# The gate and the other half of a feed-forward made in three passes from split weights and rows, and GpSimd splits the rows

## Chip, cores and metric

The kernel runs on one core of a Trainium2 chip. The metric is the time of one execution on the device, in microseconds.

## What is computed

A stack of blocks over `x` of 8 sequences, 512 tokens each, 128 wide. The change touches the second of them, a local transformer of six layers, each with an attention over windows of 32 tokens and a feed-forward. The feed-forward of one layer, cut from the reference:

```python
def ffn_layer(x, g, bln, W1, b1, W2, b2):      # x shifted: half of the width is the token before
    mu = x.mean(-1, keepdims=True)
    var = ((x - mu) ** 2).mean(-1, keepdims=True)
    xn = (x - mu) / jnp.sqrt(var + 1e-05) * g + bln
    hg = xn @ W1 + b1                          # W1 is 128 x 682
    a, gate = jnp.split(hg, 2, -1)             # 341 columns each
    return a * jax.nn.gelu(gate, approximate=False) @ W2 + b2
for i in range(DEPTH):                         # DEPTH is 6
    x = attn_layer(shift_tokens(x), ...) + x
    x = ffn_layer(shift_tokens(x), ...) + x
```

All of it is float32.

## The kernel before

The program is a row of phases with a barrier of all engines between them: the delta rule, the local transformer (`local_transformer_phase`), and behind it three attention phases and three mixtures of experts. In the local transformer every engine has its program written out by hand, with semaphores between them. The rows `xn`, `y_hat` and the hidden values lie transposed, 128 features on the partitions and 512 tokens of one sequence along the row.

The work goes by tiles of 128 tokens: 6 layers x 8 sequences x 4 tiles are 192 tiles. Each engine runs the loop `for k in range(-2, ALL + 8)` and does in one round pieces of several tiles: the scores of tile k, the projections of V for tile k + 1 and of Q and K for tile k + 2, and what follows them. `t` is the tile's place in its sequence, 0 to 3. The feed-forward of a sequence is strewn over the rounds of the next two: the turn into rows and the statistics at t = 1, normalising (`ffn_normalise`, then `scale_norm`, both on ScalarE) at t = 2, the gate product on TensorE (`ffn_gate`) and the GELU on ScalarE at t = 3, the other half (`ffn_a`) and the product of both at t = 0 of the next round of four, and the way back (`ffn_out`) at t = 1.

TensorE's order within a round is: scores (L1205, L1212), V and half of QK (L1184 to L1186), the turn of the attended values (L1273), the other half of QK, the turn of the probabilities (L1249), two turns of normed Q and K (L1262), the weighing of values (L1288) around the output projection (L1300), and last the piece of feed-forward of this round. The second turn at L1262 waits for VectorE's `products` (L1605) of tile k + 2. VectorE's order is: centre the scores (L1585, L1588), which waits for the scores; `normalise` for the two halves (L1595), which waits for GpSimd's `rotate` (L1526) and `invert_norms` (L1532, L1534) of the round before; `products` for two halves (L1605, four operations); then sums, divisions and the feed-forward's pieces. GpSimd does `rotate` of both halves, which waits for `products`, and then `invert_norms` of both.

The projections of V, Q and K are already made in three passes: the weights and the rows are each split in two float32r parts (`hi`, the value rounded by the copy, and `lo`, what is left), and hi x hi, lo x hi and hi x lo are added in PSUM. The feed-forward's products are plain float32.

In the code below `HCH` are the three chunks of the 341 hidden columns (128, 128 and 85), and `seq(key, n)` and `tile(key, m)` give the value that a semaphore has once that step is done for sequence n or tile m.

Of the kernel before, what the change touches and what calls it, by code (L numbers as in the profile page):

```python
# [8 lines left out]
F32 = mybir.dt.float32  # L9
F32R = mybir.dt.float32r  # L10
BF16 = mybir.dt.bfloat16
I32 = mybir.dt.int32
ALU = mybir.AluOpType
# [3 lines left out]
P = 128  # L17
SEQS = 8
TOKENS = 512
# [5 lines left out]
class Phase:  # L25
# [6 lines left out]
    def sb(self, name, shape, dtype=F32):  # L32
        return self.ctx.enter_context(self.nc.sbuf_tensor(f"{self.name}_{name}", shape, dtype))
# [956 lines left out]
def local_transformer_phase(nc, g, name, w):  # L990
# [7 lines left out]
    HIDDEN = 341  # L998
# [10 lines left out]
    FFN_TURN, FFN_BACK, FFN_HIDDEN, FFN_OUT = (6, 7), 6, (6, 7, 3), 3  # L1009

    def body(ph):
        sb = ph.sb
# [4 lines left out]
        w1 = sb("w1", [P, 2 * HIDDEN])  # L1017
# [26 lines left out]
        y_tok = sb("y_tok", [P, TOKENS])  # L1044
# [2 lines left out]
        var_eps = sb("var_eps", [P, TILES])  # L1047
        rstd = sb("rstd", [P, TILES])
        shift = sb("shift", [P, TILES])
        y_hat = sb("y_hat", [P, TOKENS])  # L1050
        xn = sb("xn", [P, TOKENS])
        gates = sb("gates", [P, 3, TOKENS])
        table_pick = sb("table_pick", [P, 3])
        bank = ph.ps("bank", [P, 8, TOKENS])

# [5 lines left out]
        per_seq = {"ffn_turned": 1, "ffn_back": 1, "gate_done": 3, "a_done": 3, "w2_done": 1,  # L1061
                   "ys_hi_ready": 1, "y_tok_ready": 1, "xn_ready": 1, "gelu_done": 3,
                   "stats_ready": 1, "aggregated": 1, "var_ready": 1, "y_hat_ready": 1, "shift_ready": 1, "prod_ready": 3, "seq_done": 1,
                   "ys_ready": 1, "rstd_ready": 1}
        q = {k: ph.sem(k) for k in (*per_tile, *per_seq)}
        consts_loaded, wqkv_loaded, wo_loaded, ffn_loaded = (ph.sem(k) for k in ("consts_loaded", "wqkv_loaded", "wo_loaded", "ffn_loaded"))
        vals_loaded = [ph.sem(f"vals_loaded{i}") for i in range(2)]
        split_hi, split_lo = ph.sem("split_hi"), ph.sem("split_lo")
        masks_ready, tables_ready, pads_ready = ph.sem("masks_ready"), ph.sem("tables_ready"), ph.sem("pads_ready")
        CONST_LOADS, FFN_LOADS = 16 * 4, 16 * 11  # L1070
        PE_MADE = ("scores_done", "v_projected", "qk_projected", "probs_turned", "qk_turned", "out_turned", "pv_done", "wo_done",
# [1 line left out]
        ACT_MADE = ("exp_done", "v_copied", "squared", "probs_t_ready", "qkt_copied", "out_copied", "ys_hi_ready", "y_tok_ready", "y_hat_ready", "xn_ready", "gelu_done")  # L1073
        DVE_MADE = ("max_ready", "centred", "qk_normed", "products_ready", "norms_ready", "sums_inverted", "att_ready", "y_added",
                    "stats_ready", "aggregated", "var_ready", "shift_ready", "prod_ready", "seq_done")
        POOL_MADE = ("rotated", "norms_guarded", "inv_norms_ready", "ys_ready", "rstd_ready")

        def credit(eng, made):

# [8 lines left out]
        def seq(key, n, k=None):  # L1088

            c = per_seq[key]  # L1090
            return (n + 2) * c + (c if k is None else k)
# [9 lines left out]
        def is_seq(n):  # L1101
            return 0 <= n < RUNS
# [11 lines left out]
        with nc.Block() as block:  # L1114
# [62 lines left out]
            def _(pe):  # L1177
# [141 lines left out]
                def ffn_back(n, k):  # L1319
# [3 lines left out]
                        last = nc.tensor.transpose(bank[:, FFN_BACK, t * P:(t + 1) * P], y_hat[:, t * P:(t + 1) * P], g.ident[:])  # L1323
                    last.then_inc(q["ffn_back"], 1)

                def ffn_gate(n, k):
                    pe.wait_ge(q["xn_ready"], seq("xn_ready", n))
                    pe.wait_ge(ffn_loaded, FFN_LOADS * (n // SEQS + 1))
                    after_qk(k)
                    pe.wait_ge(q["seq_done"], seq("seq_done", n - 1))  # L1330
                    for i, (h0, hn) in enumerate(HCH):
                        nc.tensor.matmul(bank[0:hn, FFN_HIDDEN[i], :], w1[:, HIDDEN + h0:HIDDEN + h0 + hn], xn[:], start=True, stop=True).then_inc(q["gate_done"], 1)

                def ffn_a(n, k):
                    after_qk(k)
                    for i, (h0, hn) in enumerate(HCH):
                        pe.wait_ge(q["gelu_done"], seq("gelu_done", n, i + 1))
                        nc.tensor.matmul(bank[0:hn, FFN_HIDDEN[i], :], w1[:, h0:h0 + hn], xn[:], start=True, stop=True).then_inc(q["a_done"], 1)

                def ffn_out(n, k):  # L1340
                    pe.wait_ge(q["prod_ready"], seq("prod_ready", n))
# [4 lines left out]
                for k in range(-2, ALL + 8):  # L1346
                    n, t = k // TILES, k % TILES
# [33 lines left out]
            def _(act):  # L1381
# [54 lines left out]

                def copy_turned(n):
                    act.wait_ge(q["ffn_turned"], seq("ffn_turned", n))
                    act.wait_ge(q["y_hat_ready"], seq("y_hat_ready", n - 1))
                    for odd in range(2):  # L1440
                        last = nc.scalar.copy(y_tok[:].rearrange("p (t a d) -> p t a d", a=2, d=HD)[:, :, odd, :],
                                              bank[:, FFN_TURN[odd], 0:TILES * HD].rearrange("p (t d) -> p t d", d=HD))
                    last.then_inc(q["y_tok_ready"], 1)

                def ffn_normalise(n):
                    act.wait_ge(q["shift_ready"], seq("shift_ready", n))
                    act.wait_ge(q["ffn_back"], seq("ffn_back", n - 1))
                    for t in range(TILES):
                        cols = slice(t * P, (t + 1) * P)
                        last = nc.scalar.activation(y_hat[:, cols], y_tok[:, cols], ACT.Identity, bias=shift[:, t:t + 1], scale=rstd[:, t:t + 1])  # L1450
                    last.then_inc(q["y_hat_ready"], 1)

                def scale_norm(n):
                    act.wait_ge(ffn_loaded, FFN_LOADS * (n // SEQS + 1))
                    act.wait_ge(q["ffn_back"], seq("ffn_back", n))
                    act.wait_ge(q["a_done"], seq("a_done", n - 1))
                    nc.scalar.activation(xn[:], bank[:, FFN_BACK, :], ACT.Identity, bias=ln[:, 1:2], scale=ln[:, 0:1]).then_inc(q["xn_ready"], 1)

                def gelus(n):
# [44 lines left out]
            @block.gpsimd  # L1504
            def _(pool):
                norm.gpsimd(pool)
                nc.gpsimd.memset(k_t[:, :, 0:BACK], 0.0)
                nc.gpsimd.memset(v_tile[:].rearrange("p a c d -> p (a c) d")[:, :, HD:HD + 1], 1.0)
                nc.gpsimd.memset(vals[:, :, 0].rearrange("p a h d -> p a (h d)"), 0.0).then_inc(pads_ready, 1)
                credit(pool, POOL_MADE)  # L1510

                def read_sequence(n):

                    s = n % SEQS
                    pool.wait_ge(q["ys_hi_ready"], seq("ys_hi_ready", n))
                    nc.gpsimd.tensor_tensor(ys_lo[0:HD, n % 2, :], g.XHP[0:HD, s, 1:], ys_hi[0:HD, n % 2, :].bitcast(F32), ALU.subtract)
                    nc.gpsimd.tensor_tensor(ys_lo[HD:P, n % 2, :], g.XHP[HD:P, s, 0:TOKENS], ys_hi[HD:P, n % 2, :].bitcast(F32),  # L1517
                                            ALU.subtract).then_inc(q["ys_ready"], 1)
                    pool.wait_ge(q["ys_ready"], seq("ys_ready", n))

                def rotate(m, a):

                    pool.wait_ge(q["products_ready"], tile("products_ready", m, a + 1))
                    for half in range(2):
                        to, of = slice(32 * half, 32 * half + 32), slice(32 - 32 * half, 64 - 32 * half)
                        last = nc.gpsimd.tensor_tensor(of_heads(rot, a)[:, :, to], of_heads(rot, a)[:, :, to], of_heads(sines, a)[:, :, of], ALU.add)  # L1526
                    last.then_inc(q["rotated"], 1)

                def invert_norms(m, a):
                    cols = slice(a * HEADS, (a + 1) * HEADS)  # L1530
                    pool.wait_ge(q["norms_ready"], tile("norms_ready", m, a + 1))
                    nc.gpsimd.tensor_scalar(norm2c[:, cols], norm2[:, cols], 1e-24, None, ALU.max).then_inc(q["norms_guarded"], 1)  # L1532
                    pool.wait_ge(q["norms_guarded"], tile("norms_guarded", m, a + 1))
                    nc.gpsimd.tensor_tensor(inv_norm[:, cols], norm2c[:, cols], g.minus_half[:, cols], ALU.pow).then_inc(q["inv_norms_ready"], 1)  # L1534

                def invert_deviation(n):
                    pool.wait_ge(q["var_ready"], seq("var_ready", n))
                    nc.gpsimd.tensor_tensor(rstd[:], var_eps[:], g.minus_half[:, 0:TILES], ALU.pow).then_inc(q["rstd_ready"], 1)

                read_sequence(0)  # L1540
                read_sequence(1)
                for k in range(-2, ALL + 8):
                    n, t = k // TILES, k % TILES
                    if t == 2 and is_seq(n - 1):
                        invert_deviation(n - 1)
                    if is_tile(k + 2):
                        rotate(k + 2, 0)
                        rotate(k + 2, 1)
                    if t == 1 and k > 4 and is_seq(n + 1):
                        pool.wait_ge(q["rotated"], tile("rotated", k + 2))  # L1550
                        read_sequence(n + 1)
                    if is_tile(k + 2):
                        invert_norms(k + 2, 0)
                        invert_norms(k + 2, 1)
# [726 lines left out]
```

## Time and profile before

| | us |
|---|---|
| median of 3 runs | 4835.25 (4828.43 to 4840.26) |
| the profiled execution | 4829.31 |
| its span, first to last instruction | 4827.3 |
| TensorE busy with matmuls | 4203.5 (87%) |
| VectorE busy | 3623.3 (75%) |
| GpSimd busy | 2848.6 (59%) |
| ScalarE busy | 2544.5 (53%) |

Busy times are shares of the span and overlap. L1332 is line 1332 of the kernel. A matmul of float32 operands stands in the trace as two instructions, so three products are six rows. Ends of matmuls are modelled, so that the distance from start to start tells what one costs in a row of many.

### The profile page before, as it was taken

The numbers are of one execution on the slowest core, as the hardware profiler recorded it, in microseconds if no ns is written. First come the engines' busy times: TensorE is split into PE (matmuls) and PEld (weight loads), VectorE is DVE, ScalarE is ACT, GpSimd is POOL, SyncE is SP. The second block draws the span as 40 slices with busy tenths as digits, with TensorE's granted clock in tenths as the row PEclk, the third lists the DMA queues.
The fourth block names the chain that finished last, engine by engine and source line by source line (L and its number), as shares of the span: only waits on it lengthen the run. The fifth ranks groups of instructions, "written<-read, shape, count | busy, mean of one in ns | idle before, by whom it ended". The sixth has DMA issues, their size and how long they took to land. (4 is left out here: it accounts for less than half of the span.)

```text
span 4827.3 us, 167150 instructions
## 1 busy us (share of the span) xinstructions
PE 4203.5 (87%) x70698; PEld 3372.8 (70%) x70890; DVE 3623.3 (75%) x5894; ACT 2544.5 (53%) x3896; POOL 2848.6 (59%) x2141
## 2 busy tenths in 40 slices
PE   6997899999999999999999999999997749658667
PEld 5885677777777777777777777777775338548447
DVE  4445888888888888888888888888885564564554
ACT  2232455656566555665566655566554316546435
POOL 2123777777777777777776777767773037516025
PEclk9677999999999999999999999999999869868878
DMA  0001222233222322222222222222221021222022
GB/s 25 0 0 37 77 63 64 62 80 75 64 62 63 91 64 64 70 80 67 63 65 80 73 64 62 68 69 68 64 64 43 1 59 48 70 60 55 13 63 75
DMA packets 214198, 281.51 MB, mean 58 GB/s; under 512 B 58878, under 2 KB 103716, under 8 KB 212740
## 3 DMA queue, kind: packets, MB, share of 16 engines
q1 hardware_dynamic: 203972, 251.85, 20.1%
q0 software_dynamic: 9536, 19.55, 1.5%
q8 instruction: 545, 8.93, 0.8%
q14 instruction: 145, 1.19, 0.1%
HBM read 54.88 MB, written 18.28 MB: 15 GB/s over the span
## 5 line engine op out<-in xcount | busy, mean ns | idle before, releaser
L1526 POOL TENSOR_TENSOR local_rot<-local_rot,local_sines 128x512 f32<-128x512 f32 x768 | 955.1, 1277 | 825.6 <-DVE local_sines L1605 825.6
L1534 POOL TENSOR_TENSOR local_inv_norm<-local_norm2c,minus_half 128x16 f32<-128x16 f32 x384 | 1127.0, 2935 | 31.9
L1413 ACT COPY local_v_tile<-local_bank 128x1024 f32<-128x1024 f32 x192 | 195.1, 1016 | 714.5 <-PE local_bank L1186 707.9
L1184 PE MATMUL local_bank<-local_wqkv_hi,local_ys_hi 128*128 128x512 f32 x1152 | 491.0, 426 | 22.9 <-POOL local_ys_lo L1517 10.4
L1262 PE MATMUL local_bank<-ident,local_normed 128*128 128x128 f32 x3072 | 405.2, 275 | 91.6 <-DVE local_sines L1605 81.3
L1595 DVE TENSOR_TENSOR local_normed<-local_rot,local_inv_norm 128x1024 f32<-128x1024 f32 x384 | 455.2, 1217 | 32.4 <-issue 26.0
L1605 DVE TENSOR_TENSOR local_rot<-local_bank,local_table 128x1024 f32<-128x1024 f32 x384 | 466.2, 1214 | 8.1 <-issue 7.0
L1605 DVE TENSOR_TENSOR local_sines<-local_bank,local_table 128x1024 f32<-128x1024 f32 x384 | 465.4, 1212 | 0.0
L1610 DVE TENSOR_REDUCE local_norm<-local_squares 128x16 f32<-128x1024 f32 x384 | 463.5, 1207 | 0.0
L1185 PE MATMUL local_bank<-local_wqkv_lo,local_ys_hi 128*128 128x512 f32 x1152 | 454.1, 394 | 0.0
L1186 PE MATMUL local_bank<-local_wqkv_hi,local_ys_lo 128*128 128x512 f32 x1152 | 452.5, 393 | 0.0
L1585 DVE TENSOR_REDUCE local_top<-local_bank 128x16 f32<-128x1024 f32 x192 | 234.7, 1222 | 274.3 <-PE local_bank L1212 274.3
L1262 PEld LDWEIGHTS local_bank<-ident,local_normed 128*128 128x128 f32 x3072 | 339.5, 141 | 133.2 <-issue 121.0
L1300 PE MATMUL local_bank<-local_att_t,local_wo 128*128 128x128 f32 x3072 | 396.6, 282 | 2.3 <-ACT local_att_t L1435 1.3
L1418 ACT ACTIVATE local_squares<-local_bank 128x1024 f32<-128x1024 f32 x384 | 392.6, 1023 | 9.2 <-PE local_bank L1186 6.7
L1300 PEld LDWEIGHTS local_bank<-local_att_t,local_wo 128*128 128x128 f32 x3072 | 359.7, 192 | 20.3 <-ACT local_att_t L1435 1.5
L1288 PE MATMUL local_bank<-local_vals,local_probs_t 64*32 64x65 f32 x24576 | 337.7, 225 | 3.5 <-issue 1.6
L1212 PEld LDWEIGHTS local_bank<-local_k_t,local_q_t 64*32 64x32 f32 x24576 | 257.4, 105 | 104.4 <-issue 103.9
L1288 PEld LDWEIGHTS local_bank<-local_vals,local_probs_t 64*32 64x32 f32 x24576 | 271.3, 106 | 62.7 <-issue 38.5
L1212 PE MATMUL local_bank<-local_k_t,local_q_t 64*32 64x64 f32 x24576 | 292.2, 226 | 18.5 <-issue 18.2
L1620 DVE TENSOR_TENSOR local_att<-local_bank,local_inv_sum 128x512 f32<-128x512 f32 x384 | 265.4, 691 | 13.1
L1184 PEld LDWEIGHTS local_bank<-local_wqkv_hi,local_ys_hi 128*128 128x128 f32 x1152 | 217.4, 189 | 78.3 <-issue 25.5
(420 smaller groups left out, 9050.3 us busy)
## 6 DMA issues: line engine op xcount, KB each, us to landing
local_vals<-local_v_tile SPq DMA_DIRECT2D x1152, 130.0 KB
local_vals<-local_v_tile SPq DMA_DIRECT2D x672, 65.0 KB
local_stage<-in_L_ffn_Wqkv SPq DMA_DIRECT2D x6, 1536.0 KB, 7.7
moe_w<-y_rows SPq DMA_DIRECT2D x32, 256.0 KB, 5.1
moe_w<-in_L_ffn_W SPq DMA_DIRECT2D x3, 2048.0 KB, 9.6
x_rows<-moe_rows SPq DMA_DIRECT2D x12, 512.0 KB, 3.9
local_wo<-in_L_ffn_Wo SPq DMA_DIRECT2D x6, 512.0 KB, 8.6
moe_taken<-x_rows,moe_take POOLq DMA_INDIRECT x149, 2.6
```

The lines of the kernel that those rows point to most:

```text
L1184: nc.tensor.matmul(out, hi, wqkv_hi[:, d0:d1], start=True, stop=False)
L1185: nc.tensor.matmul(out, hi, wqkv_lo[:, d0:d1], start=False, stop=False)
L1186: return nc.tensor.matmul(out, lo, wqkv_hi[:, d0:d1], start=False, stop=True)
L1212: last = nc.tensor.matmul(bank[b * BLOCK:(b + 1) * BLOCK, SCORES[odd], c * WIN:(c + 1) * WIN], q_t[rows, c, b * BLOCK:(b + 1) * BLOCK], k_ ...
L1262: last = nc.tensor.transpose(bank[:, QK_TURN[a][j // 4], j % 4 * P:(j % 4 + 1) * P], normed[:, (8 * a + j) * P:(8 * a + j + 1) * P], g.ide ...
L1288: last = nc.tensor.matmul(bank[b * BLOCK:(b + 1) * BLOCK, WEIGHED[i][odd], j * (HD + 1):(j + 1) * (HD + 1)], probs_t[rows, c, b * BLOCK:(b ...
L1300: last = nc.tensor.matmul(bank[:, WO_BANK, 0:P], wo[:, c, :], att_t[:, c, :], start=(c == 0), stop=(c == CH - 1))
L1526: last = nc.gpsimd.tensor_tensor(of_heads(rot, a)[:, :, to], of_heads(rot, a)[:, :, to], of_heads(sines, a)[:, :, of], ALU.add)
L1534: nc.gpsimd.tensor_tensor(inv_norm[:, cols], norm2c[:, cols], g.minus_half[:, cols], ALU.pow).then_inc(q["inv_norms_ready"], 1)
L1595: nc.vector.tensor_tensor(of_heads(normed, a), of_heads(rot, a), inv_norm[:, a * HEADS:(a + 1) * HEADS].unsqueeze(2).to_broadcast([P, HEAD ...
L1605: last = nc.vector.tensor_tensor(of_heads(out, a), src, table[:, m % TILES, row, :].unsqueeze(1).to_broadcast([P, HEADS, HD]), ALU.mult)
L1610: nc.vector.tensor_reduce(norm2[:, cols], of_heads(squares, a), AX, ALU.add).then_inc(q["norms_ready"], 1)
```

## The change

`ffn_gate` and `ffn_a` make each product from three float32r matmuls instead of one float32 matmul. ScalarE copies the 128x682 weights of a layer into `w1_hi` ahead of `xn` in `scale_norm` of the layer's first sequence. GpSimd gets a new step `split_rows` at t = 3, behind `rotate` and ahead of `invert_norms`: once per layer it makes `w1_lo`, and for every sequence `xn_hi` (a copy) and `xn_lo` (a subtraction). TensorE's gate now waits for `xn_split`. To make room, `xn` lies in the buffer of `y_tok`, and `y_hat` in the first part of `gates`.

```diff
-        y_hat = sb("y_hat", [P, TOKENS])
-        xn = sb("xn", [P, TOKENS])
+        xn = y_tok
+        w1_hi, w1_lo = (sb(n, [P, 2 * HIDDEN], F32R) for n in ("w1_hi", "w1_lo"))
+        xn_hi, xn_lo = (sb(n, [P, TOKENS], F32R) for n in ("xn_hi", "xn_lo"))
         gates = sb("gates", [P, 3, TOKENS])
+        y_hat = gates[:, 0, :]
...
+                def hidden(out, h0, hn):
+
+                    cols = slice(h0, h0 + hn)
+                    nc.tensor.matmul(out, w1_hi[:, cols], xn_hi[:], start=True, stop=False)
+                    nc.tensor.matmul(out, w1_lo[:, cols], xn_hi[:], start=False, stop=False)
+                    return nc.tensor.matmul(out, w1_hi[:, cols], xn_lo[:], start=False, stop=True)
+
                 def ffn_gate(n, k):
-                    pe.wait_ge(q["xn_ready"], seq("xn_ready", n))
-                    pe.wait_ge(ffn_loaded, FFN_LOADS * (n // SEQS + 1))
+                    pe.wait_ge(q["xn_split"], seq("xn_split", n))
+                    pe.wait_ge(w1_lo_ready, n // SEQS + 1)
                     after_qk(k)
                     pe.wait_ge(q["seq_done"], seq("seq_done", n - 1))
                     for i, (h0, hn) in enumerate(HCH):
-                        nc.tensor.matmul(bank[0:hn, FFN_HIDDEN[i], :], w1[:, HIDDEN + h0:HIDDEN + h0 + hn], xn[:], start=True, stop=True).then_inc(q["gate_done"], 1)
+                        hidden(bank[0:hn, FFN_HIDDEN[i], :], HIDDEN + h0, hn).then_inc(q["gate_done"], 1)
...
-                        nc.tensor.matmul(bank[0:hn, FFN_HIDDEN[i], :], w1[:, h0:h0 + hn], xn[:], start=True, stop=True).then_inc(q["a_done"], 1)
+                        hidden(bank[0:hn, FFN_HIDDEN[i], :], h0, hn).then_inc(q["a_done"], 1)
...
                 def copy_turned(n):
                     act.wait_ge(q["ffn_turned"], seq("ffn_turned", n))
-                    act.wait_ge(q["y_hat_ready"], seq("y_hat_ready", n - 1))
+                    act.wait_ge(q["xn_split"], seq("xn_split", n - 1))
...
                 def ffn_normalise(n):
                     act.wait_ge(q["shift_ready"], seq("shift_ready", n))
-                    act.wait_ge(q["ffn_back"], seq("ffn_back", n - 1))
+                    act.wait_ge(q["w2_done"], seq("w2_done", n - 1))
...
                     act.wait_ge(q["a_done"], seq("a_done", n - 1))
+                    if n % SEQS == 0:
+                        nc.scalar.copy(w1_hi[:], w1[:]).then_inc(w1_hi_ready, 1)
                     nc.scalar.activation(xn[:], bank[:, FFN_BACK, :], ACT.Identity, bias=ln[:, 1:2], scale=ln[:, 0:1]).then_inc(q["xn_ready"], 1)
...
+                def split_rows(n):
+
+                    if n % SEQS == 0:
+                        pool.wait_ge(w1_hi_ready, n // SEQS + 1)
+                        nc.gpsimd.tensor_tensor(w1_lo[:], w1[:], w1_hi[:].bitcast(F32), ALU.subtract).then_inc(w1_lo_ready, 1)
+                    pool.wait_ge(q["xn_ready"], seq("xn_ready", n))
+                    nc.gpsimd.tensor_copy(xn_hi[:], xn[:]).then_inc(q["xn_hi_ready"], 1)
+                    pool.wait_ge(q["xn_hi_ready"], seq("xn_hi_ready", n))
+                    nc.gpsimd.tensor_tensor(xn_lo[:], xn[:], xn_hi[:].bitcast(F32), ALU.subtract).then_inc(q["xn_split"], 1)
+
...
                         rotate(k + 2, 0)
                         rotate(k + 2, 1)
+                    if t == 3 and is_seq(n - 1):
+                        split_rows(n - 1)
                     if t == 1 and k > 4 and is_seq(n + 1):
```

On GpSimd, in the round t = 3 of a sequence that is not the first of its layer, this stands before the change (from `rotate` on; `local_norm` is the sums of squares):

```order
L1526 TENSOR_TENSOR local_rot<-local_rot,local_sines 128x16x32 x4
L1532 TENSOR_SCALAR local_norm2c<-local_norm 128x16
L1534 TENSOR_TENSOR local_inv_norm<-local_norm2c,minus_half 128x16
L1532 TENSOR_SCALAR local_norm2c<-local_norm 128x16
L1534 TENSOR_TENSOR local_inv_norm<-local_norm2c,minus_half 128x16
```

And with the change (`local_y_tok` is now also `xn`):

```order
L1538 TENSOR_TENSOR local_rot<-local_rot,local_sines 128x16x32 x4
L1558 CAST local_xn_hi<-local_y_tok 128x512
L1560 TENSOR_TENSOR local_xn_lo<-local_y_tok,local_xn_hi 128x512
L1544 TENSOR_SCALAR local_norm2c<-local_norm 128x16
L1546 TENSOR_TENSOR local_inv_norm<-local_norm2c,minus_half 128x16
L1544 TENSOR_SCALAR local_norm2c<-local_norm 128x16
L1546 TENSOR_TENSOR local_inv_norm<-local_norm2c,minus_half 128x16
```

Two instructions stand behind the four of `rotate` and ahead of the norms; in the first sequence of a layer a subtraction of 128x682 (`local_w_lo`) stands ahead of the two.

On TensorE, at the end of the same round, before the change (the output projection, the values, the gate, and the scores of the next round):

```order
L1300 MATMUL local_bank<-local_att_t,local_wo 128x128 x8
L1288 MATMUL local_bank<-local_vals,local_probs_t 32x65 x32
L1332 MATMUL local_bank<-local_xn,local_w 128x512 x2
L1332 MATMUL local_bank<-local_xn,local_w 85x512
L1205 MATMUL local_bank<-local_band,local_ident 128x512 x2
```

And with the change:

```order
L1303 MATMUL local_bank<-local_att_t,local_wo 128x128 x8
L1291 MATMUL local_bank<-local_vals,local_probs_t 32x65 x32
L1332 MATMUL local_bank<-local_xn_hi,local_w_hi 128x512
L1333 MATMUL local_bank<-local_xn_hi,local_w_lo 128x512
L1334 MATMUL local_bank<-local_xn_lo,local_w_hi 128x512
L1332 MATMUL local_bank<-local_xn_hi,local_w_hi 128x512
L1333 MATMUL local_bank<-local_xn_hi,local_w_lo 128x512
L1334 MATMUL local_bank<-local_xn_lo,local_w_hi 128x512
L1332 MATMUL local_bank<-local_xn_hi,local_w_hi 85x512
L1333 MATMUL local_bank<-local_xn_hi,local_w_lo 85x512
L1334 MATMUL local_bank<-local_xn_lo,local_w_hi 85x512
L1208 MATMUL local_bank<-local_band,local_ident 128x512 x2
```

The three products of the gate are nine matmuls, at the same place: behind all the attention's work of the round and ahead of the next scores. The same holds for `ffn_a` one round later.

## Rows read from the trace of the kernel before

**Rows 1.** Busy time by stretch: us, then each engine busy (instructions), granted clock, DMA.

```profile
1600.00:2100.00 500.00, 474.63 (x9920) 373.32 (x9949) 438.28 (x560) 304.10 (x370) 366.09 (x263) 1.00 0.26 66
```

**Rows 2.** Who waited for whom, 1000 to 3000 us: total, times, longest.

```profile
PE local_bank L1262 <- DVE local_sines L1605: 44.6, 116, 1.2
```

**Rows 3.** Timeline of TensorE, rounds t = 3 and t = 0: start, duration, work, [idle before].

```profile
2016.88 1.06 PE L1262 MATMUL local_bank<-ident,local_normed 128*128 128x128 f32 x8 [0.20 <-DVE local_sines L1605]
...
2021.44 2.84 PE L1332 MATMUL local_bank<-local_xn,local_w 128*128 128x512 f32 x6
2024.33 0.38 PE L1205 MATMUL local_bank<-local_band,local_ident 128*128 128x512 bf16 x1
...
2026.06 0.50 PE L1184 MATMUL local_bank<-local_wqkv_hi,local_ys_hi 128*128 128x512 f32 x1
2026.40 0.40 PE L1185 MATMUL local_bank<-local_wqkv_lo,local_ys_hi 128*128 128x512 f32 x1
...
2028.95 1.04 PE L1273 MATMUL local_bank<-ident,local_att 128*128 128x128 f32 x8
...
2037.88 2.84 PE L1338 MATMUL local_bank<-local_xn,local_w 128*128 128x512 f32 x6
2040.78 0.38 PE L1205 MATMUL local_bank<-local_band,local_ident 128*128 128x512 bf16 x1
```

**Rows 4.** Timeline of VectorE in the same rounds.

```profile
2015.52 1.21 DVE L1605 TENSOR_TENSOR local_sines<-local_bank,local_table 128x1024 f32<-128x1024 f32 x1
...
2026.16 1.22 DVE L1585 TENSOR_REDUCE local_top<-local_bank 128x16 f32<-128x1024 f32 x1 [3.04 <-PE local_bank L1212]
...
2028.56 2.35 DVE L1595 TENSOR_TENSOR local_normed<-local_rot,local_inv_norm 128x1024 f32<-128x1024 f32 x2
...
2039.48 2.10 DVE L1649 SCALAR_TENSOR_TENSOR local_gates<-local_bank,local_b,local_gates 128x512 f32<-128x512 f32 x3
2042.61 1.23 DVE L1585 TENSOR_REDUCE local_top<-local_bank 128x16 f32<-128x1024 f32 x1 [1.03 <-PE local_bank L1212]
```

**Rows 5.** Timeline of GpSimd in the round t = 3.

```profile
2016.81 4.99 POOL L1526 TENSOR_TENSOR local_rot<-local_rot,local_sines 128x512 f32<-128x512 f32 x4 [3.74 <-DVE local_sines L1605]
2021.73 0.29 POOL L1532 TENSOR_SCALAR local_norm2c<-local_norm 128x16 f32<-128x16 f32 x1
2022.10 2.93 POOL L1534 TENSOR_TENSOR local_inv_norm<-local_norm2c,minus_half 128x16 f32<-128x16 f32 x1
...
2025.35 2.93 POOL L1534 TENSOR_TENSOR local_inv_norm<-local_norm2c,minus_half 128x16 f32<-128x16 f32 x1
```

**Rows 6.** Groups of GpSimd's instructions: busy, mean ns of one | idle before.

```profile
L1517 POOL TENSOR_TENSOR local_ys_lo<-XH,local_ys_hi 64x512 fp32r<-64x512 f32 x48 | 56.3, 1174 | 2.8
...
L2023 POOL TENSOR_TENSOR delta_wkbd<-delta_wkb,delta_e_dec 128x512 f32<-128x512 f32 x8 | 8.3, 1043 | 0.0
...
L1509 POOL MEMSET local_vals<- 128x1040 f32 x1 | 1.0, 964 | 0.0
```

**Rows 7.** Timeline of ScalarE: `xn` at t = 2, V's copy of the next round.

```profile
2007.92 0.78 ACT L1457 ACTIVATE local_xn<-local_bank,local_ln 128x512 f32<-128x512 f32 x1 [0.86 <-issue]
2011.32 1.02 ACT L1413 COPY local_v_tile<-local_bank 128x1024 f32<-128x1024 f32 x1 [2.62 <-PE local_bank L1186]
```

**Rows 8.** Timeline of TensorE at three idle stretches near and in the phase's end.

```profile
3284.37 0.68 PE L1212 MATMUL local_bank<-local_k_t,local_q_t 64*32 64x64 f32 x43 [1.91 <-issue]
...
3682.75 1.97 PE L1249 MATMUL local_bank<-ident,local_scores 128*128 128x128 f32 x8 [2.64 <-ACT local_scores L1406]
...
3713.04 4.70 PE L1332 MATMUL local_bank<-local_xn,local_w 128*128 128x512 f32 x6 [0.92 <-ACT local_xn L1457]
```

**Rows 9.** Busy time by stretch behind these; the clock is third from the end.

```profile
3285.00:3288.00 3.00, 3.00 (x18) 2.35 (x15) 2.88 (x3) 1.33 (x2) 1.26 (x1) 1.00 0.02 5
...
3684.00:3686.00 2.00, 0.81 (x13) 0.43 (x19) 0.00 (x0) 1.23 (x2) 0.00 (x0) 0.50 0.00 0
...
3712.00:3716.00 4.00, 3.08 (x5) 1.42 (x5) 0.00 (x0) 2.95 (x4) 0.00 (x0) 0.50 0.02 4
```

More of the change, by code:

```diff
@@ L1063, in body @@
                    "stats_ready": 1, "aggregated": 1, "var_ready": 1, "y_hat_ready": 1, "shift_ready": 1, "prod_ready": 3, "seq_done": 1,
-                   "ys_ready": 1, "rstd_ready": 1}
+                   "ys_ready": 1, "rstd_ready": 1, "xn_hi_ready": 1, "xn_split": 1}
         q = {k: ph.sem(k) for k in (*per_tile, *per_seq)}
@@ L1068, in body @@
         split_hi, split_lo = ph.sem("split_hi"), ph.sem("split_lo")
+        w1_hi_ready, w1_lo_ready = ph.sem("w1_hi_ready"), ph.sem("w1_lo_ready")
         masks_ready, tables_ready, pads_ready = ph.sem("masks_ready"), ph.sem("tables_ready"), ph.sem("pads_ready")
@@ L1075, in body @@
                     "stats_ready", "aggregated", "var_ready", "shift_ready", "prod_ready", "seq_done")
-        POOL_MADE = ("rotated", "norms_guarded", "inv_norms_ready", "ys_ready", "rstd_ready")
+        POOL_MADE = ("rotated", "norms_guarded", "inv_norms_ready", "ys_ready", "rstd_ready", "xn_hi_ready", "xn_split")
         def credit(eng, made):
```

## Prediction

> **What bounds the kernel now.** First the busy time by stretch: in the middle of the local transformer TensorE is busy 474.6 of 500 us at a granted clock of 1.00, the full 2.4 GHz [rows 1]. An engine busy 95% of a stretch that runs in rounds is either the bound or close behind one, so the next view is who waited for whom: TensorE waits before its second turn (L1262) for VectorE's `products`, 116 times in 2000 us, 44.6 us in all [rows 2]. That is once a round, and mostly short. The timelines show why. At t = 3 VectorE ends the first half of `products` at 2016.73 (2015.52 + 1.21) [rows 4] and TensorE starts the turn at 2016.88 [rows 3]. From there TensorE works without a gap through values, output projection, gate (2021.44), scores, and VectorE stands idle for 3.04 us until the scores are there at 2026.16 [rows 4]; then VectorE goes through four operations and the two of the first product, and TensorE, which makes its projections meanwhile, waits for it again. So the round is one loop that passes through both engines: `products` -> TensorE's second turn to scores -> VectorE's centring to `products`. The feed-forward's piece stands in TensorE's half of the loop, with no slack. A microsecond taken off it, or put ahead of it, is a microsecond of the round.
>
> **What the three passes give.** A gate of float32 costs 2.89 us from its start to the next instruction (2021.44 to 2024.33), and `ffn_a` 2.90 (2037.88 to 2040.78) [rows 3]. Passes of the new kind and shape are in the trace: twelve of them, the same hi, lo, hi pattern with 512 columns, take 2026.06 to 2028.95, 2.89 us, the first 0.34 and the other eleven 0.232 each [rows 3]. Nine are 0.34 + 8 x 0.232 = 2.19 us. So each group gets 0.70 us shorter, 1.40 per sequence. At t = 0 VectorE has its own work before it centres: it ends its three products at 2041.58 (2039.48 + 2.10) and waits 1.03 us for the scores [rows 4]; 0.70 of it goes, 0.33 is left, so the saving passes through. Nothing hides it, and nothing but this is gained.
>
> **What GpSimd's split costs.** `xn` is there early (ScalarE ends it at 2008.70 [rows 7]), and GpSimd stands idle for 3.74 us ahead of `rotate` [rows 5]. But the order puts the split behind `rotate`, and `rotate` starts at the same event as TensorE's turn, the end of `products` at 2016.73. TensorE needs 4.71 us from there to the gate. GpSimd starts at 2016.81 and is free for the next instruction at 2021.73 [rows 5], 5.00 us from the event. Then come the copy (c), a wait for itself (0.08: the small operation ends at 2022.02, the next starts at 2022.10 [rows 5]), the subtraction (s), and the release of TensorE (0.12, after the 0.15 from VectorE to the turn above). The gate waits W = 5.00 + c + 0.08 + s + 0.12 - 4.71 = 0.49 + c + s.
>
> s: the same operation on half of the partitions takes 1.174 us; `rotate`'s additions, 4.99 us for four, are 1.25 each; a multiply of the same size takes 1.043 [rows 5, 6]. I take 1.17, with 1.04 and 1.25 as bounds. c: no copy of GpSimd is in the trace. Below it stands a memset, 964 ns for 1040 elements, 0.47 us for 512, which reads nothing; above it the multiply that reads a tile and a small operand, 1.04 [rows 6]. A copy with one input is nearer to the memset: 0.65. So W = 2.31 us, with 2.00 and 2.78 as ends. The Trainium skill (GPSIMD Engine Reference, Engine selection and the cycle accounting ahead of it) sends elementwise work to VectorE, about twice as fast with two inputs, and gives 769 ns for a tight loop over 512 elements; with that as c W would be 2.43 and the sum 6 us more.
>
> Per sequence the loop gets W - 1.40 = 0.91 us longer. 46 of the 48 sequences have their gate inside the rounds: 42 us. In the first sequence of each layer the subtraction of 128x682 is ahead of the split, 1.17 x 682 / 512 + 0.08 = 1.64 us, and 6 times that is 10 us. The last two gates stand behind the last tile, where TensorE waits for `xn` anyway, 0.92 us in the row at 3713.04 [rows 8]; there c + 0.08 + s + 0.12 - 1.40 = 0.62 us are added twice, 1 us.
>
> **What lies beside other work.** `invert_norms` moves back by c + 0.08 + s = 1.90 us. Its second power ends at 2028.28 [rows 5] and VectorE's second `normalise` needs it near 2029.7 (the middle of the pair at 2028.56 [rows 4]), 1.4 us of slack; and VectorE is itself W - 0.70 = 1.61 us later, so 0.3 of the slack goes. Without that cover up to 1.9 us per sequence would be added. ScalarE's copy of the weights costs under the 1.02 us of a copy of 128x1024, six times, against 2.62 us of idle time before V's copy [rows 7]: nothing. The GELUs start later with the gate, and what follows on ScalarE is later with it. The new waits for buffers (`xn_split` of the sequence before at t = 1, `w2_done` at t = 2) are for steps some rounds back: nothing. No DMA is added or moved.
>
> **What the wait does to TensorE's clock.** An idle stretch of 2.31 us has no like inside the rounds of this phase, where the clock stays at 1.00. At the phase's end there is one of 2.64 us ahead of the row at 3682.75: the clock is 0.50 (1.2 GHz) behind it and eight turns take 1.97 us [rows 8, 9] where 1.06 is usual [rows 3]. One of 1.91 us ahead of 3284.37 left it at 1.00 [rows 8, 9]. 2.31 lies between; in the first sequences of a layer it is 3.95. I take it that seven in ten waits end in a fall. The price of one: a float32 gate at 0.50 takes 4.70 us, not 2.84 [rows 3, 8, 9], a factor of 1.65, so the new gate would lose 1.4 us; where the fall comes later, it hits the scores, which lose less. I take 1.2 us, with 1.6 as upper end: 0.7 x 46 x 1.2 = 39 us. The Trainium skill (TensorE: Matmul & The Clock Gate, "Why this matters for your kernels") warns of this: idle gaps between bursts of matmuls bring the lower clock back. The trace agrees, by the 2.64 us row.
>
> **Sum.** 42 + 10 + 1 + 39 = 92 us. The profiled execution took 4829.3; with 92 it is 4921. The median of the runs shown is 5.9 us above that execution, so the forecast for the median is 4927 us, 1.9% slower.
>
> **The rivals.**
> - *The gate waits, but the clock holds.* For it speaks the idle stretch of 1.91 us without a fall [rows 8, 9]; against it the one of 2.64 us. Then 53 us are added: 4888.
> - *The split is ready before TensorE comes, and the kernel is faster.* The mechanism: TensorE's gate finds `xn_split` done, or nearly, and the 1.40 us are kept. It decides at W = 1.40, c + s = 0.91 us. With no wait at all the gain is 46 x 1.40 = 64 us: 4771. Against it: the cheapest two-input row of this width is 1.04 alone [rows 6], and the copy comes on top. The idle 3.74 us of GpSimd are ahead of `rotate` and the order doesn't use them.
> - *The passes do not get cheaper here*, or the slack of the norms fails. Against the first speak twelve passes of the same pattern in 2.89 us [rows 3], against the second 1.4 us of slack. Together with a clock that stays down longer than one gate this gives 4990 or more.
> - *It doesn't do what it says*, the loop having slack that I missed, so that gain and loss both vanish: 4835. Against it, the wait of every round [rows 2].
>
> **How the numbers follow.** Forecast 0.68; clock holds 0.19; above 4985 0.05; no change 0.03; faster 0.05. With the lower ends (c 0.47, s 1.04, no fall) it is 28 + 9 + 1 = 38 us, 4873; with the upper ends (W 2.78, nine falls in ten at 1.6) 63 + 10 + 2 + 66 = 141 us, 4976. The range is 4873 to 4976, and leaves out the faster and same cases and part of the worst. About 0.3% (15 us) is what a measurement of this kernel can tell from no change. Faster by more 0.05, within 0.03, slower 0.92.
>
> **What the new profile would show.** The gate's first matmul with about 2.3 us of idle time, released by GpSimd's subtraction into `xn_lo`, in each of 46 sequences, and about 4 us in six of them. Nine passes from start to next in 2.2 us, where the clock is full. `ffn_a` without a wait. GpSimd's copy at 0.5 to 1.0 us and its subtraction at 1.0 to 1.25. VectorE's wait for the scores behind the gate longer by 1.6 us (from 3.04), behind `ffn_a` shorter by 0.7 (from 1.03), and no wait of `normalise` for the powers. A granted clock below 1.00 in most stretches around the gate. I am wrong if the gate's wait is under 1.4 us, if the rounds that hold it don't grow by W - 0.70, or if the clock stays at 1.00 throughout.

## The result and the profile after

| | us |
|---|---|
| before, median | 4835.77 (4824.91 to 4843.23) |
| with the change, median | 4948.99 (4937.53 to 4957.0) |
| ratio | 1.0234 (95%: 1.022 to 1.0248) |
| profiled execution's span | 4935.8 |

The kernel is 2.3% slower, 113 us. The forecast was 4927, 92 us more, with a range to 4976: sign and range held, and 22 us were missing.

Busy time of the engines, from the page of after:

```profile
PE 4192.1 (85%) x70986; PEld 3431.2 (70%) x71178; DVE 3620.2 (73%) x5894; ACT 2548.6 (52%) x3902; POOL 2944.3 (60%) x2243
```

Nothing in these shares looks bad: TensorE even has less to do (4192.1 us against 4203.5), GpSimd 96 us more. The cost is in the waits. Who waited for whom, 600 to 3700 us, after (total, times, longest):

```profile
DVE local_top L1609 <- PE local_bank L1215: 369.8, 131, 8.7
...
PE local_bank L1332 <- POOL local_xn_lo L1560: 106.5, 45, 3.8
```

The second row is new: the gate waits for GpSimd's subtraction, 45 times in this stretch, and up to 3.8 us in the first sequence of a layer. The first row is what follows from it: in the same stretch of the kernel before, VectorE's wait for the scores is

```profile
DVE local_top L1585 <- PE local_bank L1212: 264.9, 135, 3.6
```

105 us less. The wait is handed on to the other engine of the loop, as [rows 2, 4] have it, but that 105 equals the 106.5 above is chance. Counted by round, VectorE's wait for the scores grows by 132 us behind the rounds t = 3 (the gate's waits and a slower TensorE, less what the gate saves), and falls by 16 us behind the rounds t = 0, where `ffn_a` is shorter. GpSimd's timeline, after, in a round t = 3:

```profile
1996.71 4.97 POOL L1538 TENSOR_TENSOR local_rot<-local_rot,local_sines 128x512 f32<-128x512 f32 x4 [3.76 <-DVE local_sines L1629]
2001.62 0.61 POOL L1558 CAST local_xn_hi<-local_y_tok 128x512 fp32r<-128x512 f32 x1
2002.31 1.26 POOL L1560 TENSOR_TENSOR local_xn_lo<-local_y_tok,local_xn_hi 128x512 fp32r<-128x512 f32 x1
```

It is [rows 5] with two instructions behind `rotate`; the 3.76 us of idle time ahead of it are still there. TensorE in the same round (the first pass, the last, and the band's product behind them):

```profile
2003.63 0.50 PE L1332 MATMUL local_bank<-local_xn_hi,local_w_hi 128*128 128x512 f32 x1 [2.23 <-POOL local_xn_lo L1560]
2003.97 0.52 PE L1333 MATMUL local_bank<-local_xn_hi,local_w_lo 128*128 128x512 f32 x1
2004.28 0.63 PE L1334 MATMUL local_bank<-local_xn_lo,local_w_hi 128*128 128x512 f32 x1
...
2006.84 0.63 PE L1334 MATMUL local_bank<-local_xn_lo,local_w_hi 128*85 128x512 f32 x1
2007.61 0.38 PE L1208 MATMUL local_bank<-local_band,local_ident 128*128 128x512 bf16 x1
```

The first pass runs at full speed, the second takes 0.31 us from start to start, and from the third on each takes 0.43 us in place of 0.23: the clock fell just behind the wait. One sequence earlier the wait was as long and it did not fall:

```profile
1936.66 0.50 PE L1332 MATMUL local_bank<-local_xn_hi,local_w_hi 128*128 128x512 f32 x1 [2.25 <-POOL local_xn_lo L1560]
...
1938.62 0.39 PE L1334 MATMUL local_bank<-local_xn_lo,local_w_hi 128*85 128x512 f32 x1
1939.08 0.38 PE L1208 MATMUL local_bank<-local_band,local_ident 128*128 128x512 bf16 x1
```

2.42 us from the first pass to the band's product here, 3.98 there. Busy time by stretch of both (granted clock third from the end) says the same, 1.00 and 0.76:

```profile
1935.00:1939.00 4.00, 2.34 (x9) 1.62 (x11) 1.00 (x3) 1.26 (x2) 3.84 (x4) 1.00 0.16 37
2002.00:2006.00 4.00, 2.37 (x7) 1.76 (x8) 0.98 (x3) 0.69 (x1) 3.83 (x4) 0.76 0.14 33
```

VectorE's wait for the scores behind this slow gate, which was 3.04 us in [rows 4]:

```profile
2009.45 1.23 DVE L1609 TENSOR_REDUCE local_top<-local_bank 128x16 f32<-128x1024 f32 x1 [6.43 <-PE local_bank L1215]
```

**A ruler for the rounds.** The whole span is too coarse to see where time goes, so I cut the local transformer at the band's product, from one to the next. Each kind has 47 or 48 rounds, and 46 of those at t = 3 hold a gate; the gate is the last work of a t = 3 round, `ffn_a` of a t = 0 round. Median lengths, us:

| round | t = 0 | t = 1 | t = 2 | t = 3 | sum of all |
|---|---|---|---|---|---|
| before | 16.45 | 16.95 | 15.94 | 16.67 | 3180.9 |
| after | 15.99 | 16.95 | 15.89 | 19.83 | 3294.7 |

The difference of the sums is 113.8 us, where the two profiled spans differ by 108.5 and the medians by 113: all of the loss lies here. t = 3 gives +132.1, t = 0 -19.2 and the other two +0.9. Counted in the trace, the clock fell behind 27 of the 46 waits that lie in the rounds: behind all six of the first sequences of a layer (3.4 to 3.8 us long), and behind 21 of the other forty (1.6 to 2.3 us).

### The profile page after: what moved, and what is told of

It is laid out like the page before. It is cut to its first block and busy times, and to the rows that moved or that the text cites. A ratio compares the mean times of both kernels' runs of the same rounds, so it can differ in the third digit from the quotient of the medians.

```text
span 4935.8 us, 167836 instructions
## 1 busy us (share of the span) xinstructions
PE 4192.1 (85%) x70986; PEld 3431.2 (70%) x71178; DVE 3620.2 (73%) x5894; ACT 2548.6 (52%) x3902; POOL 2944.3 (60%) x2243
## 5 line engine op out<-in xcount | busy, mean ns | idle before, releaser
L1187 PE MATMUL local_bank<-local_wqkv_hi,local_ys_hi 128*128 128x512 f32 x1152 | 490.8, 426 | 24.6 <-POOL local_ys_lo L1529 10.4
L1619 DVE TENSOR_TENSOR local_normed<-local_rot,local_inv_norm 128x1024 f32<-128x1024 f32 x384 | 454.9, 1217 | 30.3 <-issue 23.7
L1187 PEld LDWEIGHTS local_bank<-local_wqkv_hi,local_ys_hi 128*128 128x128 f32 x1152 | 217.2, 189 | 77.9 <-issue 26.0
```

The costliest lines, as they stand in the source:

```text
L1187: nc.tensor.matmul(out, hi, wqkv_hi[:, d0:d1], start=True, stop=False)
L1619: nc.vector.tensor_tensor(of_heads(normed, a), of_heads(rot, a), inv_norm[:, a * HEADS:(a + 1) * HEADS].unsqueeze(2).to_broadcast([P, HEAD ...
```

## The experiments

They were timed in two batches, each against the kernel before on the same chip: median 4831.1 in the first (`split_ahead`, `a_only`, `busy_wait`, `act_hi`), 4833.2 in the second. Line numbers shift by a few between the kernels.

**1. `split_ahead`: the same split, one place earlier.**

```diff
+                    if t == 3 and is_seq(n - 1):
+                        split_rows(n - 1)
                     if is_tile(k + 2):
                         rotate(k + 2, 0)
                         rotate(k + 2, 1)
-                    if t == 3 and is_seq(n - 1):
-                        split_rows(n - 1)
```

> GpSimd's split stands ahead of rotate, in the 3.74 us in which GpSimd waits for products; all else as in the changed kernel. Theory (the wait behind rotate costs 112 us and the clock's falls 40 us, and each group of nine passes saves 0.47 us): the gate's wait is gone, no falls of the clock in the rounds, 4835 - 92 x 0.47 = 4792 us. Rival 1 (a group saves 0.70 us, as the prediction had it): 4771 us. Rival 2 (the time goes to the passes themselves or to GpSimd's extra work, not to the place of the split): stays near 4949 us.

Measured: 4816.1 (4811.0 to 4824.56), ratio 0.9969 (0.9959 to 0.9979). The gate's wait is gone and the clock falls behind no gate (one fall near 600 us, ahead of the first gate, is in every trace, that of before too). So the place of the two instructions, and not the three passes, made the change slow. But it is 24 us short of 4792: against the kernel before it gains 15 us, not 43. The rounds say where: t = 0 is 15.98 as hoped, t = 3 is 16.63, hardly shorter than 16.67. GpSimd and VectorE of this kernel in a t = 3 round:

```profile
2603.82 0.93 POOL L1558 CAST local_xn_hi<-local_y_tok 128x512 fp32r<-128x512 f32 x1
2604.83 2.15 POOL L1560 TENSOR_TENSOR local_xn_lo<-local_y_tok,local_xn_hi 128x512 fp32r<-128x512 f32 x1
```

```profile
2603.06 2.76 DVE L1619 TENSOR_TENSOR local_normed<-local_rot,local_inv_norm 128x1024 f32<-128x1024 f32 x2
```

Copy and subtraction now run beside VectorE's `normalise`, and both grow: 0.93 for 0.61, 2.15 for 1.26, and 2.76 for the pair that takes 2.35 in [rows 4]. `normalise` is in the loop, so its 0.4 us eat most of the 0.47 that the shorter gate gives. The group of `normalise`, here and after (busy, mean ns of one):

```profile
L1619 DVE TENSOR_TENSOR local_normed<-local_rot,local_inv_norm 128x1024 f32<-128x1024 f32 x384 | 484.4, 1294 | 30.8 <-issue 24.0 <-POOL local_inv_norm L1546 6.4
```

```profile
L1619 DVE TENSOR_TENSOR local_normed<-local_rot,local_inv_norm 128x1024 f32<-128x1024 f32 x384 | 454.9, 1217 | 30.3 <-issue 23.7
```

The Trainium skill (SBUF, Who interferes with whom) has a rule for this: a VectorE instruction with two inputs in SBUF and a GpSimd instruction that reads SBUF hold each other up. By that rule, the trace agrees: `normalise` has `rot` and `inv_norm` as inputs, both in SBUF, and goes from 1217 to 1294 ns. It made a prediction that could be tried, in experiment 7.

**2. `a_only`: only `ffn_a` in three passes.** The gate stays a float32 product from `xn` and waits for nothing new; `ffn_a`, a round later, waits for `xn_split`. GpSimd's split stays behind `rotate`.

```diff
                 def ffn_gate(n, k):
-                    pe.wait_ge(q["xn_split"], seq("xn_split", n))
-                    pe.wait_ge(w1_lo_ready, n // SEQS + 1)
+                    pe.wait_ge(q["xn_ready"], seq("xn_ready", n))
+                    pe.wait_ge(ffn_loaded, FFN_LOADS * (n // SEQS + 1))
...
                 def ffn_a(n, k):
+                    pe.wait_ge(q["xn_split"], seq("xn_split", n))
+                    pe.wait_ge(w1_lo_ready, n // SEQS + 1)
```

> One part alone: the gate is made in float32 from xn as before and doesn't wait for the split; ffn_a, a round later, is made in three passes. Theory: no wait, one group of 0.47 us saved in 46 sequences, 22 us, 4813 us. Rival 1 (0.70 us per group): 4803 us. Rival 2 (the split costs by delaying the powers behind it, not by the gate's wait): above 4835 us, up to 4835 + 46 x 1.9 = 4922 us.

Measured: 4847.76 (4839.96 to 4861.51), ratio 1.003 (1.002 to 1.004), 17 us slower where 22 or 32 us of gain were expected. The second rival holds, at a small price. (The profiled execution is 14 us above this median.) Group of `normalise`, and the waits in 600 to 3700 us:

```profile
L1621 DVE TENSOR_TENSOR local_normed<-local_rot,local_inv_norm 128x1024 f32<-128x1024 f32 x384 | 459.1, 1219 | 62.7 <-issue 38.8 <-POOL local_inv_norm L1548 23.7
```

```profile
PE local_bank L1265 <- DVE local_sines L1631: 105.1, 175, 4.3
```

VectorE idles 62.7 us ahead of `normalise` in place of 30.3 after. TensorE's wait for the second turn also grows, to 105.1 us from 71.2 before. The powers that the split delays by 1.9 us are late as soon as the gate's own wait doesn't cover them, and `normalise` waits. In the median round t = 0 this takes the whole saving (16.53 against 16.45 before), and in the six first sequences of a layer it costs 4 us each; there TensorE idles 3.2 to 3.3 us before the second turn, and behind five of the six the clock fell. So there are two separate costs of the place behind `rotate`: the gate's wait, and this one hidden under it.

**3 and 4. `busy_wait` and `busy_wait_short`: TensorE is kept busy through the wait.** Matmuls of an identity into a bank that the gate then overwrites stand ahead of the wait for `xn_split`, 19 (34 in the first sequence of a layer); in the short form 10 and 17.

```diff
+                    for _ in range(17 if n % SEQS == 0 else 10):
+                        nc.tensor.matmul(bank[:, FFN_HIDDEN[0], 0:P], g.ident[:], g.ident[:], start=True, stop=True)
+                    pe.wait_ge(q["xn_split"], seq("xn_split", n))
+                    pe.wait_ge(w1_lo_ready, n // SEQS + 1)
```

> The changed kernel, with 19 matmuls of 128 columns (34 in a layer's first sequence) put in the gate's wait, into a bank that the gate then overwrites; they should end just before the split does. Theory (40 of the 109 us are the lower clock after the idle stretch): the wait stays, the clock stays at 1.00 in the rounds, 4949 - 40 = 4909 us. Rival (the falls cost nothing that counts, or do not come from the idle stretch): 4949 us or, if the extra matmuls end late, more.

Measured: 5007.7 (5005.09 to 5009.83), ratio 1.0363 (1.0349 to 1.0376). I had sized the filler wrongly: each of these float32 products is two instructions, as in the group

```profile
L1341 PE MATMUL local_bank<-ident 128*128 128x128 f32 x2004 | 238.4, 279 | 0.9 <-ACT local_y_tok L1472 0.9
```

so it took 4.3 us (38 x 0.112) and ran 2.0 us past the split. No clock fell behind a gate. The time has both in it: counted in the trace the gates start 104 us later in all than after, and the loss is 63 us more (176.6 against 113.2), so some 41 us came back. The short form separates the two.

> The changed kernel with half as many matmuls in the gate's wait (10, and 17 in a layer's first sequence), since a float32 matmul of 128 columns is two instructions of 0.109 us; they now fill 2.2 of the 2.3 us. Theory (the lower clock after the idle stretch costs 40 us): wait as long as in the changed kernel, no fall in the rounds, 113 - 40 = 73 us above the kernel before, 4904 us. Rival (falls cost nothing): 4944 us.

Measured: 4915.25 (4900.55 to 4915.91), ratio 1.0161 (1.0145 to 1.0178). TensorE's timeline, and the stretch around it:

```profile
2601.29 2.50 PE L1341 MATMUL local_bank<-ident 128*128 128x128 f32 x20
2603.61 0.50 PE L1332 MATMUL local_bank<-local_xn_hi,local_w_hi 128*128 128x512 f32 x1
```

```profile
2600.00:3100.00 500.00, 473.45 (x9872) 388.14 (x9899) 424.27 (x545) 293.32 (x357) 369.51 (x272) 1.00 0.27 68
```

The filler fills the wait and no more (the gate starts 0.05 us behind the subtraction, here and after), the clock falls behind no gate, and the rounds t = 3 come to 894.3 us in place of 930.1: 36 us. The falls cost 36 us by this, 40 by the difference of the gates in the trace of after (below). The median is 11 us above the 4904 of the theory and 29 below the rival's 4944. Useless work on an idle engine makes the kernel 0.7% faster than after: with the wait filled the gates run at the full clock, and with the wait idle 27 of 46 do not.

**5. `act_hi`: ScalarE makes `xn_hi`.** ScalarE copies `xn` right behind making it, at t = 2; GpSimd has only the subtraction left behind `rotate`.

```diff
                     nc.scalar.activation(xn[:], bank[:, FFN_BACK, :], ACT.Identity, bias=ln[:, 1:2], scale=ln[:, 0:1]).then_inc(q["xn_ready"], 1)
+                    act.wait_ge(q["xn_ready"], seq("xn_ready", n))
+                    nc.scalar.copy(xn_hi[:], xn[:]).then_inc(q["xn_hi_ready"], 1)
...
-                    pool.wait_ge(q["xn_ready"], seq("xn_ready", n))
-                    nc.gpsimd.tensor_copy(xn_hi[:], xn[:]).then_inc(q["xn_hi_ready"], 1)
```

> ScalarE makes xn_hi right behind xn at t = 2; GpSimd only subtracts behind rotate. The gate's wait should shrink by the copy and its own wait, 0.69 us, to 1.6 us. Theory (the fall of the clock hangs on the length of the idle stretch, and 1.6 us leave it at 1.00 but for the six first sequences): 4949 - 32 - 35 = 4882 us, with 6 to 8 falls. Rival (falls as often as with 2.3 us): 4917 us with some 27 falls.

Measured: 4884.44 (4880.34 to 4891.9), ratio 1.0106 (1.0093 to 1.0119), with 8 falls of the clock, as the theory had it. The wait in 600 to 3700 us:

```profile
PE local_bank L1332 <- POOL local_xn_lo L1560: 77.7, 46, 3.1
```

A wait that is 0.6 to 0.7 us shorter each time gives 60 us over 46 sequences, twice its own length: the other half is 19 falls that don't happen. Six of the eight that are left stand behind the six waits of 3.1 us; behind the forty waits of 0.9 to 1.6 us there is none. The other two are not the gate's: each stands behind an idle stretch of 2.0 us at the first projection (L1187) of a t = 3 round, of which experiment 8 has more. The price of a wait is not linear in its length.

**6. `wait_only`: the wait without the passes.** The split and its wait stay; `hidden` is the single float32 product again.

```diff
-                    nc.tensor.matmul(out, w1_hi[:, cols], xn_hi[:], start=True, stop=False)
-                    nc.tensor.matmul(out, w1_lo[:, cols], xn_hi[:], start=False, stop=False)
-                    return nc.tensor.matmul(out, w1_hi[:, cols], xn_lo[:], start=False, stop=True)
+                    return nc.tensor.matmul(out, w1[:, cols], xn[:], start=True, stop=True)
```

> Split, its buffers and the gate's wait as in the changed kernel, but gate and ffn_a are single float32 matmuls from w1 and xn again: the cost without the gain. Theory: the 106 us of waits inside the rounds and some 27 falls at about 1.5 us each come on top of the kernel before, nothing is saved, 4831 + 106 + 40 = 4977 us. Rival (the falls belong to the float32r passes, not to the idle stretch): 4937 us.

Measured: 4983.51 (4980.6 to 4989.63), ratio 1.0314 (1.03 to 1.0328). So the passes alone are worth about 37 us against after (4983.5 - 4833.2 = 150.3 here, 113.2 there), and the round t = 0, which has no wait, is at 16.45 as before. With 0.47 us a group they would be worth 43, with 0.70 64. The two kernels differ in their falls too: here 20 gates stand behind one, of 4.65 us on average against 2.89 without, 1.76 each or 35 us; after, 27 falls cost 40. These 5 us bring 37 to about 42, as 0.47 has it. The rival, that the falls belong to the float32r passes, is out: the 20 falls are there without the passes.

**7. `ahead_apart`: the split ahead of `rotate`, and away from `normalise`.** `split_ahead` with one wait more: GpSimd starts when VectorE's `normalise` of this round is done.

```diff
+                    if t == 3 and is_seq(n - 1):
+                        if is_tile(k + 1):
+                            pool.wait_ge(q["qk_normed"], tile("qk_normed", k + 1))
+                        split_rows(n - 1)
```

> As split_ahead, and GpSimd's split waits until VectorE has done normalise of this round, so that the two do not run together. In split_ahead normalise and the split stretched each other (one pair of normalise 2.76 us, not 2.35; the subtraction 2.15, not 1.26). Theory (this is what split_ahead lacked): normalise is back at 1.22 us, the round of the gate 0.47 us shorter, 4831 - 43 = 4788 us, some more for the six first sequences, whose split now ends behind products: 4792 us. Rival (the missing 28 us of split_ahead are something else): 4816 us.

Measured: 4792.8 (4784.96 to 4797.0), ratio 0.9913 (0.9897 to 0.9929), where the theory had 4792: 40 us faster than before, and 3.1% faster than the change. The groups, this kernel:

```profile
L1621 DVE TENSOR_TENSOR local_normed<-local_rot,local_inv_norm 128x1024 f32<-128x1024 f32 x384 | 455.5, 1218 | 31.7 <-issue 25.1 <-POOL local_inv_norm L1546 6.4
```

```profile
L1560 POOL TENSOR_TENSOR local_xn_lo<-local_y_tok,local_xn_hi 128x512 fp32r<-128x512 f32 x48 | 61.7, 1286 | 3.9
```

`normalise` is back from 1294 to 1218 ns, the subtraction from 1987 to 1286. Nothing was taken out of GpSimd's work; it was only told to start later, by 1.62 us ahead of this copy:

```profile
2593.77 0.61 POOL L1558 CAST local_xn_hi<-local_y_tok 128x512 fp32r<-128x512 f32 x1 [1.62 <-DVE local_normed L1621]
2594.47 1.28 POOL L1560 TENSOR_TENSOR local_xn_lo<-local_y_tok,local_xn_hi 128x512 fp32r<-128x512 f32 x1
2596.17 4.97 POOL L1538 TENSOR_TENSOR local_rot<-local_rot,local_sines 128x512 f32<-128x512 f32 x4 [0.42 <-DVE local_sines L1631]
```

It still ends before `rotate` can start (0.42 us of idle time are left). The round t = 3 is 16.21 and t = 0 15.99, each 0.46 below before: 46 x 0.92 = 42 us.

**8. `ahead_apart_act`: the same, with `xn_hi` made by ScalarE** (both edits, of 5 and 7, together).

> As ahead_apart, with xn_hi made by ScalarE at t = 2, so that GpSimd only subtracts (1.26 us) in the 2.4 us between normalise and products. Theory: as ahead_apart, and the six first sequences are covered too, 4831 - 43 = 4788 us. Rival (ScalarE's added 0.6 us per sequence delays V's copy): above 4795 us.

Measured: 4803.85 (4799.02 to 4807.65), ratio 0.9938 (0.9924 to 0.9951), 11 us slower than `ahead_apart`. The median rounds are the same (15.99 and 16.23); three falls of the clock lie in the rounds of the gate, where `ahead_apart` has none, and the rounds' sum is 5.6 us longer. The trace shows where they come from. In the last sequence of a layer ScalarE also splits the next layer's projection weights (`wqkv_hi`), VectorE makes `wqkv_lo` from it, and TensorE's first projection waits for that. The waits in 600 to 3700 us, of `ahead_apart` and then of this kernel:

```profile
DVE local_wqkv_lo L1605 <- ACT local_wqkv_hi L1403: 6.4, 5, 1.3
PE local_bank L1187 <- DVE local_wqkv_lo L1605: 5.8, 4, 1.9
```

```profile
PE local_bank L1187 <- DVE local_wqkv_lo L1605: 9.9, 5, 2.0
DVE local_wqkv_lo L1605 <- ACT local_wqkv_hi L1403: 9.7, 5, 1.9
```

ScalarE's copy of `xn_hi` (0.62 us) now stands ahead of that split, TensorE idles 1.98 us there five times, where `ahead_apart` has 1.3 us and once 1.9, and all three falls come within 1.3 us of the end of such a wait. So the rival holds in the time, and what ScalarE delays is the weights' split and not V's copy. The wait and its falls stand in the profiled execution, which is 7 us slower than that of `ahead_apart`; no run took them away again, and what makes up the other 4 us of the medians stays open.

## Why the prediction came out as it did

**What bounds the kernel: right.** The gate's piece has no slack. The rounds t = 3 grew by 132 us, and VectorE's wait for the scores behind them by the same 132; what `ahead_apart` takes off TensorE's two groups comes off the rounds.

**The saving of the three passes: the step that failed.** The prediction took 0.70 us a group, "2.89 us from its start to the next instruction (2021.44 to 2024.33)" against 2.19. The instruction at 2024.33 isn't the next. The order has this product of the band twice, and the trace holds half of the records. The line in the trace of before (durations min/median/max, first and last start):

```profile
L1205 PEld LDWEIGHTS local_bank<-local_band,local_ident x384: 95/98/117, 494.9 to 3676.0; 128*128 128x128 bf16 x192
L1205 PE MATMUL local_bank<-local_band,local_ident x192: 379/379/634, 495.3 to 3676.2; 128*128 128x512 bf16 x192
```

Two weight loads for each matmul record: the first of the two matmuls is missing. Where both were recorded, in `a_only` with its float32 gate and in `split_ahead` with the nine passes, it looks like this:

```profile
2378.01 2.84 PE L1342 MATMUL local_bank<-local_y_tok,local_w 128*128 128x512 f32 x6
2380.68 0.60 PE L1208 MATMUL local_bank<-local_band,local_ident 128*128 128x512 bf16 x2
```

```profile
2612.88 0.50 PE L1332 MATMUL local_bank<-local_xn_hi,local_w_hi 128*128 128x512 f32 x1
...
2615.09 0.60 PE L1208 MATMUL local_bank<-local_band,local_ident 128*128 128x512 bf16 x2
```

The float32 gate costs 2.67 us (2378.01 to 2380.68), and nine passes 2.21, as forecast (2.19). The two records are 0.22 apart, so in [rows 3] too the gate ends at 2024.33 - 0.22 = 2024.11, 2.67 us from its start. By the same recorded row on both sides it is 2.89 before and 2.42 after; the difference, 0.47, is what a group saves, and a sequence 0.94 in place of 1.40. The rounds t = 0, which have only the saving, show it: 16.45 to 15.99. The term was 46 x 1.40 = 64 us and measures 46 x 0.94 = 43. These 21 us are nearly the whole gap of 22 between the forecast and the result; that so little is left over is in part luck (the sum below).

**The gate's wait: right.** W was 2.31 us, and stands as 2.23 and 2.25 in the rows above; from the start of the last matmul ahead to the gate's start it is 2.44 us in place of 0.15, 2.29 more. The copy took 0.61 (0.65 taken, 0.47 and 1.04 as bounds; the 0.77 given beside them was too dear), the subtraction 1.26 (1.17 taken; the upper bound, 1.25, was the better row). The weights' subtraction took 1.63, forecast 1.64 with its wait. By that measure all 46 waits come to 112 us, forecast 46 x 2.31 + 10 = 116.

**The clock: right in total.** Seven falls in ten at 1.2 us were 39 us. It was 27 of 46, with the gate at 3.89 us on average behind a fall and 2.42 without, 1.47 each: 40 us. Fewer falls and dearer ones; that both errors cancel is luck. `busy_wait_short` gave 36, `busy_wait` 41.

**What lies beside other work: right, and the cover was needed.** No wait of `normalise` for the powers showed up in after. `a_only` has no such cover, and there the delay costs what the passes give.

**The sum with what was measured:** waits 112, less 43 for the passes, and 40 for the clock are 109 us; the rounds grew by 114. Against the forecast's 92 that is 21 more for the passes and 1 more for the clock, 4 less for the waits and 1 less for the two gates behind the last tile, and 5 us that are in no term. That the last two corrections and these 5 us cancel is luck; what the 5 us are stays open.

**The rivals.** No change is out by the 113 us. The clock doesn't hold. "Not cheaper" is out by the rounds t = 0. The faster one had the right mechanism: where the rows are split before TensorE comes, the kernel gains. The order of this change doesn't do that; `ahead_apart` does it and stands at 4793, not 4771, since a group saves 0.47 (before less 43 is 4790).

## What to carry to other kernels

Where work is added to an engine with idle time, look where that time is: here 3.76 us were idle ahead of `rotate` and none behind it, and the place of the same instructions decided between +113 and -15 us, with one more wait, for VectorE's `normalise`, -40 us. Before a duration is taken as start to next start, check that the next instruction is the next in the program's order; a missing record moved this forecast by 21 us. When an instruction gets a new slot, look at what the neighbour on VectorE reads in that slot, and when a fast engine has to wait, price its slower restart as well as the wait.

## What the runs showed of the hardware

- Idle stretches of 1.6 to 2.3 us on TensorE ahead of the gate were followed by 1.2 GHz in 21 of 40 cases and by 2.4 GHz in the others, with the same work on both sides. With stretches of 3.1 to 3.8 us it was 12 of 12 (after and `act_hi`), with 0.9 to 1.6 us none of 40 (`act_hi`).
- GpSimd's copy of 128x512 float32 to float32r takes 0.61 us, less than half of the subtraction with two inputs (1.26). Beside `normalise` they took 0.93 and 2.15.
- With 512 columns a float32 product is 2 instructions 0.43 us apart, and three float32r passes take 3 x 0.232 = 0.70 us in place of 0.86. The gain of split passes at this width is a fifth, before the split is paid.
